# Expert results fetched two tiles, in place of three, ahead of their scatter in a ring of four buffers

## What was changed

Ahead of the scatter of tile j the fetch of tile j + 2 is issued in place of that of tile j + 3, and two fetches in place of three stand before the loop. The ring keeps its four buffers.

```diff
                 def place(j, i, at):
-                    if at is None or at + 3 < TILES:
-                        fetch(j + 3, (i + 3) % 4, None if at is None else at + 3)
+                    if at is None or at + 2 < TILES:
+                        fetch(j + 2, (i + 2) % 4, None if at is None else at + 2)
                     pool.wait_ge(idx_ready, alone(pool, j + 1))
...
-                for j in range(3):
+                for j in range(2):
                     fetch(j, j, j)
                 for j in range(4):
                     place(j, j, j)
```

## The computation

```python
gate = jnp.einsum('bsd,edm->bsem', h, w_gate)
up = jnp.einsum('bsd,edm->bsem', h, w_up)
act = jax.nn.silu(gate) * up * weights[..., None]
moe = jnp.einsum('bsem,emd->bsd', act, w_down)
return x + moe
...
h = _layernorm(h + _L0_ffn_ref(h, ...))
```

## The kernel as it stood

| what | value |
|---|---|
| time, median of 3 (lowest to highest) | 982.27 us (980.91 to 982.95) |
| the profiled execution's own time / its span | 982.0 us / 980.4 us |
| TensorE busy over the span | 844.8 us (86%) |
| GpSimd busy over the span | 547.4 us (56%) |
| TensorE busy from 912 to 945 us | 0.0 of 33 us |
| share of the chain of waits on the DMA of `token_rows_out<-yt,cidx` | 6% |

### One profiled run, no edit

The page is one execution under the profiler, slowest core; times in us unless marked ns, Lnnn a source line. Parts: engine busy times, 40 slices in busy tenths (PEclk is TensorE's granted clock), DMA queues, the critical chain, the costliest instruction groups (busy, mean ns, idle before and its releaser), DMA issues. The chain is left out here.

```text
span 980.4 us, 20651 instructions
## 1 busy us (share of the span) xinstructions
PE 844.8 (86%) x6131; PEld 760.3 (78%) x6132; DVE 533.6 (54%) x1435; ACT 354.9 (36%) x941; POOL 547.4 (56%) x508
## 2 busy tenths in 40 slices
PE   5777999999999999998733999999999999998025
PEld 4566989999999999997622999999999999996011
DVE  1554577766777677767526555555555555552006
ACT  1443565566555656565422111111111111111005
POOL 2454565766576656765645976537547433443452
PEclk8999899999999999999755999999999999999559
DMA  6115322222222222211114433131411523222126
GB/s 197 52 42 190 123 74 65 64 71 71 63 63 74 68 64 64 62 56 55 51 48 156 157 145 137 39 143 28 145 27 32 171 91 94 86 84 78 60 89 221
DMA packets 61558, 88.29 MB, mean 90 GB/s; under 512 B 19381, under 2 KB 51178, under 8 KB 60500
## 3 DMA queue, kind: packets, MB, share of 16 engines
q1 hardware_dynamic: 49056, 41.29, 14.8%
q0 software_dynamic: 10544, 45.55, 13.3%
q10 hardware_dynamic: 1924, 1.03, 0.4%
HBM read 51.34 MB, written 22.80 MB: 76 GB/s over the span
## 5 line engine op out<-in xcount | busy, mean ns | idle before, releaser
L1207 DVE CAST act_high<-L 128x512 fp32r<-128x512 f32 x86 | 53.7, 624 | 168.1 <-PE L L1297 168.1
L1057 POOL TENSOR_TENSOR w_high<-raw,nil 128x5376 fp32r<-128x5376 f32 x7 | 64.0, 9149 | 78.9 <-PE L L1275 78.9
L358 POOL TENSOR_TENSOR ot_low<-work,ot_high 128x216 fp32r<-128x216 f32 x44 | 28.2, 641 | 129.7 <-ACT ot_high L488 129.7
L1273 PE MATMUL L<-w_high,act_high 128*128 x301 | 92.0, 306 | 0.0
L347 POOL TENSOR_TENSOR work<-work 108x768 f32<-108x768 f32 x44 | 69.4, 1578 | 31.2 <-DMA work<-work 31.2
L787 PE MATMUL L<-work 128*128 128x128 f32 x616 | 81.7, 286 | 4.3 <-ACT xt_high L458 3.0
L1275 PE MATMUL L<-w_high,act_low 128*128 x301 | 85.3, 283 | 0.0
L1274 PE MATMUL L<-w_low,act_high 128*128 x301 | 85.1, 283 | 0.0
L1059 POOL TENSOR_TENSOR w_low<-raw,w_high 128x5376 fp32r<-128x5376 f32 x7 | 82.7, 11820 | 0.5
L787 PEld LDWEIGHTS L<-work 128*128 128x128 f32 x616 | 75.2, 198 | 9.0 <-ACT xt_high L458 7.2
L1129 ACT ACTIVATE sg<-Y 128x384 f32<-128x384 f32 x43 | 21.1, 491 | 148.3 <-PE Y L1275 148.3
(11 more groups left out here) (229 smaller groups left out, 2447.0 us busy)
## 6 DMA issues: line engine op xcount, KB each, us to landing
raw<-in_expert_w POOLq DMA_DIRECT2D x8, 2688.0 KB, 9.2
work<-work SPq DMA_DIRECT2D x396, 36.0 KB
work<-in_patches SPq DMA_DIRECT2D x22, 324.0 KB, 3.1
xa<-expert_rows_in SPq DMA_DIRECT2D x43, 128.0 KB, 2.1
yt<-expert_rows_out POOLq DMA_DIRECT2D x42, 128.0 KB, 2.4
raw<-token_rows_out POOLq DMA_DIRECT2D x18, 256.0 KB, 4.3
expert_rows_out<-rr SPq DMA_DIRECT2D x22, 128.0 KB, 1.7
expert_rows_out<-hc SPq DMA_DIRECT2D x21, 128.0 KB, 1.7
```

The source lines that it names most:

```text
L358: P.tensor_tensor(ot_parts[l][1][:], ot[l], ot_parts[l][0][:], ALU.subtract).then_inc(ot_low[l], 1)
L1057: P.tensor_tensor(h, raw[e % RAW][:], nil[:].to_broadcast([128, EXPERT_COLS]), ALU.add).then_inc(high_part, 1)
L1207: V.tensor_copy(high, src).then_inc(high_done, 1)
L1273: T.matmul(ps, x[0], w_high, start=start, stop=False)
```

## Measured

Faster: a run takes 4.2% less time than it did.

The changed kernel takes 940.98 us (median of four runs, 940.75 to 941.18) against 982.61 us before, measured beside it (980.91 to 983.87). The ratio is 0.958, with a 95% interval of 0.9564 to 0.9596: 41.6 us faster. The profiled execution took 941.18 us, its span 939.6 us.

What follows compares the result with a forecast made beforehand. The prediction took GpSimd's scatter loop latency as the bound: 980.4 us of span, less 43.4 for the earlier last scatter and 1 for shorter final work, gives 936, about 937.5 us as time, range 931 to 946.

Steps and rivals of the forecast that it cites:

- What bounds the kernel there: Before the final stage, the latency of GpSimd's scatter loop, 3.99 us a round, sets its start; TensorE stood idle 45.49 us.
- The wait goes: In GpSimd's loop, fetching two ahead leaves about 3.5 us from scatter to buffer reuse against 3.21 needed, ending the wait.
- The pace: A round of GpSimd's loop without the idle time takes 2.1 us, with loop overhead some 2.5, an estimate.
- The new bound: At the loop's end the last result, at 897.43, becomes the bound; last scatter near 900 in place of 943.37.
- The sum: Whole kernel: 980.4 - 43.4 - 1 = 936 us of span, about 937.5 as time.
- The step that failed: Behind the last scatter, the 37 us of work gets perhaps 1 us shorter because TensorE has just worked.
- The other side: In GpSimd's loop, fetches queued behind two scatters land late, at 10 us; a round takes 5 us, time 1024; slower 0.02.

## Afterwards

### Why the prediction was right, and which of its terms were off

The main cause of the measured 41.6 us: before the change each fetch by GpSimd reused a buffer whose scatter had been issued one round earlier, and waited for it to land, 75.8 us in all. That made GpSimd's scatter loop end 45.9 us after the last result of the experts. With the change the scatter is two rounds old, 2.3 us of these waits are left in the rows, and the last scatter follows the last result by 3.1 us. Two runs show that it is the age of the scatter and not the number of tiles fetched ahead: the old lead of three with a ring of eight buffers took 940.91 us, and the new lead of two with the wait for the last round's scatter put back took 981.21 us.

- **What bounds the kernel there.** The prediction took the latency of the scatter in GpSimd's loop, not TensorE, for the bound of the last stretch, because TensorE was idle for 45.49 us. Right: idle time of TensorE ahead of the final stage fell to 2.75 us.
- **The wait goes.** The prediction set about 3.5 us from a scatter to the reuse of its buffer against the 3.21 us that a landing needs, so that a margin was left. The waits nearly went (2.3 us in three rounds are left in the rows), but the margin did not exist. It came from a round taken as 2.5 us; with the old lead and a ring of eight buffers, where nothing waits for a scatter, a round took 1.95 us, and 1.95 + 1.02 = 2.97 us is less than 3.21. In the changed kernel itself the distance is 3.24 us in the median of the rounds of tiles 8 to 32, as for a landing, which points to a wait of some 0.2 us that is still there in most rounds. The forecast stood because the loop had time to spare before the last results came, not because of the margin. On the profiler's rows for such a DMA the Trainium skill, Perfetto Trace Analysis, section "DMA Instruction — SWDGE (GPSIMD)", says that the end which the profiler gives for such an instruction is that of writing descriptors, and not of moving the data. The trace agrees: the scatter's row lasts 1.02 us, while its next user still waited 2.28 us behind a row that had ended (with the wait for the last round's scatter put back in two rounds of four).
- **The pace.** 2.5 us a round was the estimate, 2.18 us were measured. The term was too large by 0.3 us, without effect on the time: the backlog was gone at tile 33, at 849 us, and waiting for results set the rest.
- **The new bound.** That the last result would take over as the bound is shown by putting the wait for the last round's scatter back in part. In one or two rounds of four it cost nothing beyond the spread of the runs (942.27 and 941.53 us); in three of four it cost 20 us (960.9 us, on a chip where the kernel before took 982.48 us).
- **The sum.** 936 us of span were predicted, 939.6 measured, and three terms make up the 3.6. The last result came at 898.98 in place of 897.43 (1.55, already there when the loop began: tile 0 was scattered 1.63 us later than before). From it to the last scatter took 3.1 us in place of 2.6 (0.5). The work behind the last scatter took 939.6 - 902.07 = 37.5 us, 1.5 more than the 36 in the sum.
- **The step that failed.** The work behind the last scatter was to become perhaps 1 us shorter, because TensorE would just have worked. That did not come. The granted clock was low again in the first products of the final stage, though TensorE had worked until 906.2 us. The stretches of before and of after, with their length, the busy time of each engine (TensorE first, then its weight loads, how many instructions in brackets), and at the end granted clock as a share of full speed, DMA share and GB/s:

```profile
950.00:953.60 3.60, 3.43 (x5) 1.61 (x6) 0.02 (x1) 0.00 (x0) 0.47 (x1) 0.58 0.74 256
```

```profile
906.20:909.00 2.80, 0.05 (x2) 0.02 (x1) 0.00 (x0) 0.00 (x0) 2.80 (x5) 1.00 0.92 271
909.00:912.00 3.00, 3.00 (x5) 1.20 (x6) 0.20 (x1) 0.00 (x0) 0.17 (x1) 0.67 0.82 269
```

Before, the products began at a mean of 0.58, between the two levels of 1.2 and 2.4 GHz: in finer slices 0.50 from 950 to 953 us and 1.00 from there. After, the clock stood at 1.00 through the idle 2.75 us and fell only once the products had begun, to a mean of 0.67: 0.50 from 910.5 to 913 us and 1.00 from 913.5. So some 3 us of the products ran at the lower level in both, and the work behind the last scatter took 37.5 us in place of 37.0. What a full clock would have given back there is not shown.

- **The other side.** Slower by fetches that land too late did not occur: the median fetch landed 2.4 us after its issue, and only the first three, issued right behind the large load of the residual, took longer (9.7 to 10.1 us). The Trainium skill, DMA: Bandwidth & Descriptors, section "Anatomy of one DMA — SWDGE (gpsimd) path", splits a DMA of this kind into about 2.0 us that do not depend on size and the bytes at 436 GB/s. By that, an estimate for 128 KB is 2.3 us, and the trace agrees with its 2.4 us.

### What to carry to other kernels

In a ring of n buffers that are both filled and emptied by DMA, with the fill issued ahead of the drain in each round as here, filling k ahead leaves the emptying DMA n - k - 1 rounds and its own issue to land. Here that was only the scatter's own 1.02 us before the change, about 3.2 us after it, and 8.8 us with the lead of three in a ring of eight. Prefetching deeper than the fill needs takes that time away from the drain. Compare both latencies with the length of a round before choosing k, and where memory allows give the ring more buffers. How much a shorter round is worth ends where the producer's last item comes later than the loop: look for the new waits on the producer, and expect a threshold.

### What the runs showed of the hardware that was not expected

At a lead of two, GpSimd's round of one fetch, one index copy and one scatter took 2.18 us, against 1.95 us where 8.8 us lay between a scatter and the reuse of its buffer (the lead of three in a ring of eight). Only 2.3 us in all stand in the rows as waits for scatters; the rest stands as issue, 0.26 to 0.40 us ahead of most scatters in place of 0.17, and as gaps of up to 0.12 us without a name. The traces point to the landing of scatters as the cause of that too. From a scatter's start to the reuse of its buffer it is 3.24 us in the median (tiles 8 to 32), against 3.21 us in the kernel before, where each round waits for a landing. And with the wait put back in two rounds of four, the rounds without it took 1.94 us, with 0.17 us of issue. So a round that waits a little need not say so in the rows: the distance from a DMA to the next use of its buffer shows it. No run was made for this alone.

TensorE's granted clock was still 1.00 when the gap of 2.75 us ended at 908.98 us, and fell when work had already come back (1.00 from 906.2 to 909 us, 0.67 from 909 to 912 us).
